# Smaller pieces between attention heads, another order of GpSimd's transfer requests, and casts placed elsewhere, in an attention and mixture-of-experts layer

**Trace summary.** How to read it: one execution, slowest core, us unless ns; L and a number is a source line. 1 busy time by engine, 2 the same in 40 slices (tenths; PEclk the granted TensorE clock), 3 DMA queues, 4 the chain that set the end, 5 groups by cost and what they waited for, 6 DMA issues and landing times.

```text
span 2662.4 us, 43071 instructions; the slowest of 8 cores (2595.3 to 2662.4 us)
## 1 busy us (share of the span) xinstructions
PE 1892.2 (71%) x16985; PEld 1264.6 (48%) x16985; DVE 775.5 (29%) x1603; ACT 451.1 (17%) x813; POOL 696.6 (26%) x796
## 2 busy tenths in 40 slices
PE   2895777885677600599779778788878788798840
PEld 1342444542354400575746736736637647557520
DVE  3235534435534320125212202202202102113124
ACT  0001344201333300120201201201101102102015
POOL 1110001101020113312334333334423434333241
PEclk9897666798666655799889889889989998898975
DMA  9999997999283995974965856947937828839657
GB/s 181 170 170 143 128 145 120 135 154 111 44 128 73 129 112 156 187 223 116 195 202 123 205 161 129 223 140 161 240 97 155 238 91 172 257 78 189 216 177 242
DMA packets 108661, 420.41 MB, mean 158 GB/s; under 512 B 44512, under 2 KB 46896, under 8 KB 96048
## 3 DMA queue, kind: packets, MB, share of 16 engines
q0 software_dynamic: 83888, 274.61, 59.7%
q1 hardware_dynamic: 24576, 143.03, 15.9%
HBM read 927.42 MB, written 184.81 MB: 418 GB/s over the span
## 4 chain that ended last, share of the span: by engine, by line
PE 47%; DMA 30%; DVE 8%; issue 8%; ACT 3%; POOL 2%; another core or an unknown queue 0%; DVEq 0%; SPq 0%; ACTq 0%; POOLq 0%
PE ps L776 19%; DMA w1A<-w1s,wi 14%; PE ps L748 13%; DMA b2s<-b,b2i 4%; DMA w1s<-w 4%; DMA xb<-x_comb 3%; PE ps L549 3%; PE ps L425 2%; DVE rc L839 2%; DMA idtab<-tokid_s,vi 2%; PE ps L571 1%; PE ps L468 1%; DMA idtab<-KT 1%; DMA W<-wv_s 1%; PE ps L504 1%
## 5 line engine op out<-in xcount | busy, mean ns | idle before, releaser
L748 PE MATMUL ps<-xTs,w1A 128*128 128x128 bf16 x10240 | 657.6, 230 | 176.2 <-DMA w1A<-w1s,wi 107.9
L748 PEld LDWEIGHTS ps<-xTs,w1A 128*128 128x128 bf16 x10240 | 635.1, 104 | 195.8 <-issue 193.6
L776 PE MATMUL ps<-w2B,hT 128*128 128x512 bf16 x2560 | 569.4, 385 | 86.5 <-DVE yst L1441 86.5
L776 PEld LDWEIGHTS ps<-w2B,hT 128*128 128x128 bf16 x2560 | 252.3, 99 | 397.1 <-issue 107.9
L1571 ACT ACTIVATE hT<-ps 128x512 bf16<-128x512 f32 x320 | 191.1, 597 | 1226.7 <-DVE ps L1425 1213.3
L1425 DVE TENSOR_TENSOR ps<-ps,b1s 128x512 f32<-128x512 f32 x320 | 223.5, 699 | 593.8 <-PE ps L748 420.4
L1441 DVE TENSOR_TENSOR yst<-ps,b2s 128x512 f32<-128x512 f32 x80 | 51.5, 686 | 526.6 <-PE ps L776 348.9
L1613 POOL DMA_DIRECT2D w1s<-w x128 | 63.5, 496 | 518.4 <-DMA w1s<-w 516.2
L1721 POOL DMA_INDIRECT w1A<-w1s,wi x112 | 110.6, 988 | 333.1 <-PE ps L748 306.1
L1730 POOL DMA_INDIRECT w2B<-w2s,w2i x112 | 110.8, 989 | 255.4 <-PE ps L776 229.6
L1536 ACT ACTIVATE Pt<-ps 128x384 bf16<-128x384 f32 x256 | 118.7, 489 | 256.9 <-PE ps L504 256.3
(11 more groups left out here) (233 smaller groups left out, 1548.5 us busy)
## 6 DMA issues: line engine op xcount, KB each, us to landing
w1s<-w POOLq DMA_DIRECT2D x128, 512.0 KB, 9.6
w2s<-w2B SPq DMA_DIRECT2D x32, 2048.0 KB
ys<-yst SPq DMA_DIRECT2D x40, 512.0 KB
xb<-x_comb POOLq DMA_DIRECT2D x42, 256.0 KB, 28.2
x_t<-x_comb SPq DMA_DIRECT2D x16, 512.0 KB, 6.6
x1s<-x_t SPq DMA_DIRECT2D x16, 512.0 KB, 10.0
w1A<-x1s SPq DMA_DIRECT2D x4, 2048.0 KB
out<-w1A SPq DMA_DIRECT2D x16, 512.0 KB
```

Of the source, the lines that this page charges most:

```text
L748: ins = t.matmul(PB[q % 4][:, fq * 128:(fq + 1) * 128], w1A[:, c * 8192 + (f8 * 8 + kc) * 128: c * 8192 + (f8 * 8 + kc) * 128 + 128], xTs[ ...
L776: ins = t.matmul(PB[bank + nh][:, :], hT[j][:, f * BT + u * 128: f * BT + u * 128 + 128], w2B[:, c * 8192 + f8 * 1024 + nh * 512: c * 8192 ...
```

**Starting point.**

| | before |
|---|---|
| time, median of 3 runs | 2665.82 us (2662.68 to 2674.96) |
| profiled execution | 2663.98 us, span 2662.4 us |
| cores, shortest to longest span | 2595.3 to 2662.4 us |
| TensorE matmuls busy | 1892.2 us, 71% |
| DMA queue of GpSimd (q0) | 274.61 MB, 59.7% of 16 engines' span |
| chain: L748 and L776 matmuls | 13% and 19% of the span |
| chain: DMA w1A<-w1s,wi | 14% |
| chain: DMA b2s<-b,b2i | 4% |
| chain: DMA w1s<-w (casts) | 4% |
| cast, median issue to landing | 9.6 us |

**Task.**

```python
# per sequence: 4096 tokens of width 1024
local = local_window_attn(x@wq, x@wk, x@wv)      # 16 heads, window 256
rem = latent_attn(x@wgq, pool(x@wgk), pool(x@wgv)) @ r_out_w
out = (sigmoid(gl) * local + sigmoid(gr) * rem) @ w_out
x = layernorm(x + out)                           # "x1"
lang = softmax(x @ lang_w.T + lang_b)
logits = x @ router_w.T + router_b + 0.1 * weights_of(lang)
top_p, top_i = top_k(softmax(logits), 2)         # 2 of 8 experts
h = gelu(x @ w1[e] + b1[e])                      # 1024 -> 4096
y = h @ w2[e] + b2[e]                            # 4096 -> 1024
x = layernorm(x + sum(top_p / sum(top_p) * y))
```

**Change tried.** Five things. The order of casts and scatters: `CA` says how many casts come before each of the first three scatters. Between heads, the output projection goes in four pieces, the x1 transposes and the router in two, each behind another head, and the copies and the norm move to other heads; the bf16 copy of x1 is made from the normalised rows, later. In group 1 the slots 1 and 2 no longer request foreign weights. GpSimd requests part by part: foreign first weights of a part, then a quarter of the own second weights; the next group's own first weights one part per slot in the second half; the output bias of a group's first slot before the group begins. The last two groups (`NST = 6`) are not copied back.

```diff
-CA = (42, 87, 99)
+CA = (46, 103, 120)
+NST = 6
+def foreign(s):
+    return s >= 2 * SG or (s >= SG + 3)
+def foreign_upto(s):
+    return sum(1 for k in range(s + 1) if foreign(k) and k % SG >= 1)
 # TensorE, attention
-            def out_proj(tc):
...
                 if tc >= 1:
                     t.wait_ge(s_x1t, tc)
                     t.wait_ge(v_nm1, tc)
-                    if tc >= 2:
-                        t.wait_ge(v_lg, tc if tc % 8 == 7 else tc - 1)
...
+                    t.wait_ge(v_lg, tc)
+            def out_quarter(k):
+                nh = k // 2
+                for kc in range(4 * (k % 2), 4 * (k % 2) + 4):
+                    ins = t.matmul(PB[6 + nh][:, :], combT[:, kc * 128:(kc + 1) * 128],
+                                   wo_t[:, kc * 1024 + nh * 512:kc * 1024 + nh * 512 + 512],
+                                   start=(kc == 0), stop=(kc == 7))
+                if k == 3:
+                    ins.then_inc(t_wo, 1)
+            def x1_half(tc, half):
...
+            def router_half(tc, half):
+                if half == 0:
+                    t.wait_ge(v_x1t, tc + 1)
+                    if tc in (4, 8, 12):
+                        t.wait_ge(v_pos, tc // 4)
+                else:
+                    t.wait_ge(s_x1t, tc + 1)
+                for kc in range(4 * half, 4 * half + 4):
                     ins = t.matmul(PB[7][:, 0:12], x1Tf[:, kc * 128:(kc + 1) * 128],
                                    lrw[:, kc * 12:(kc + 1) * 12], start=(kc == 0), stop=(kc == 7))
-                ins.then_inc(t_rt, 1)
+                if half == 1:
+                    ins.then_inc(t_rt, 1)
...
-                    if h == 0 and tc % 8 >= 2:
-                        x1_transposed(tc - 2)
-                    if h == 1 and tc in (6, 10, 14):
+                    if h in (1, 2) and tc % 8 >= 2:
+                        x1_half(tc - 2, h - 1)
+                    if h == 0 and tc in (6, 10, 14):
                         positions((tc - 6) // 4)
-                    if h == 3 and tc % 8 >= 2:
-                        router(tc - 2)
-                    if h == 4 and tc % 8 >= 1:
+                    if h in (4, 5) and tc % 8 >= 2:
+                        router_half(tc - 2, h - 4)
+                    if h == 3 and tc % 8 >= 1:
                         heads_transposed(tc - 1)
-                    if h == 7 and tc % 8 >= 1:
-                        out_proj(tc - 1)
+                    if 7 <= h <= 10 and tc % 8 >= 1:
+                        if h == 7:
+                            out_ready(tc - 1)
+                        out_quarter(h - 7)
 # TensorE, experts (the same for d_fB)
-                        if g >= 1 and j >= 1:
-                            t.wait_ge(d_fA[c], 16 * ((SG - 1) * (g - 1) + j))
+                        if j >= 1 and foreign(s):
+                            t.wait_ge(d_fA[c], 16 * foreign_upto(s))
 # ScalarE
-            def norm(tc):
+            def squares(tc):
                 s.wait_ge(v_nm1, tc + 1)
                 s.activation(combT[:, :], x1_tc[tc % 2][:, :], AF.Square, bias=ln_s[:, 1:2],
                              accum_out=ln_s[:, 2:3]).then_inc(s_sq, 1)
+            def deviation(tc):
                 s.wait_ge(s_sq, tc + 1)
...
             def normed(tc):
                 s.wait_ge(v_nmr1, tc + 1)
+                s.activation(x1_tc[tc % 2][:, :], x1_tc[tc % 2][:, :], AF.Identity, scale=ln_s[:, 4:5],
+                             bias=ln_s[:, 5:6]).then_inc(s_x1, 1)
+            def bf16_rows(tc):
+                s.wait_ge(s_x1, tc + 1)
                 if tc >= 1:
                     s.wait_ge(d_x1b, 16 * tc)
-                s.activation(x1bb[:, :], x1_tc[tc % 2][:, :], AF.Identity, scale=ln_s[:, 4:5],
-                             bias=ln_s[:, 5:6]).then_inc(s_x1b, 1)
-                s.activation(x1_tc[tc % 2][:, :], x1_tc[tc % 2][:, :], AF.Identity, scale=ln_s[:, 4:5],
-                             bias=ln_s[:, 5:6]).then_inc(s_x1, 1)
+                s.activation(x1bb[:, :], x1_tc[tc % 2][:, :], AF.Identity).then_inc(s_x1b, 1)
...
-                    if h == 1 and tc % 8 >= 2:
+                    if h == 0 and tc % 8 >= 2:
+                        bf16_rows(tc - 2)
+                    if h == 3 and tc % 8 >= 2:
                         x1_copy(tc - 2)
-                    if h == 8 and tc in (5, 9, 13):
+                    if h == 9 and tc in (5, 9, 13):
                         lang_exp((tc - 5) // 4)
-                    if h == 10 and tc % 8 >= 1:
-                        norm(tc - 1)
-                    if h == 12 and tc in (5, 9, 13):
+                    if h == 11 and tc in (5, 9, 13):
                         router_exp((tc - 5) // 4)
+                    if h == 12 and tc % 8 >= 1:
+                        squares(tc - 1)
                     if h == 13 and tc % 8 >= 1:
+                        deviation(tc - 1)
+                    if h == 15 and tc % 8 >= 1:
                         normed(tc - 1)
 # GpSimd
+            def own_second(gr, c, k):
+                n = (4 * c + k) * NE + gr
+                g.indirect_dma_start(w2B[:, c * 8192 + k * 2048:c * 8192 + (k + 1) * 2048], None, w2_rows,
+                                     bass.IndirectOffsetOnAxis(ap=whf[:, n:n + 1], axis=0),
+                                     bounds_check=bc_wf, oob_is_err=False).then_inc(d_wB[c], 16)
...
+            def first_weights(sl, c):
+                g.wait_ge(t_h, 8 * (sl - 1) + 2 * (c + 1))
+                g.indirect_dma_start(w1A[:, c * 8192:(c + 1) * 8192], None, w1s,
+                                     bass.IndirectOffsetOnAxis(ap=wi[:, c * NSLOT + sl:c * NSLOT + sl + 1], axis=0),
+                                     bounds_check=bc_w, oob_is_err=False).then_inc(d_fA[c], 16)
+            def second_weights(sl, c):
+                gr = min(sl // SG, NST)
+                g.wait_ge(t_s2, 4 * NSUB * (sl - 1) + 4 * (NSUB - 1) + c + 1)
+                g.indirect_dma_start(w2B[:, c * 8192:(c + 1) * 8192], None, w2s[0:gr * 512, :],
+                                     bass.IndirectOffsetOnAxis(ap=w2i[:, c * NSLOT + sl:c * NSLOT + sl + 1], axis=0),
+                                     bounds_check=bc_p[gr], oob_is_err=False).then_inc(d_fB[c], 16)
...
             first_biases(0)
+            second_bias(0)
             g.wait_ge(v_wh, 2)
             for gr in range(NE):
                 last = gr * SG + SG - 1
                 for j in range(1, SG):
-                    own_second(gr, j - 1)
-                    if gr >= 1:
-                        first_weights(gr * SG + j)
+                    for c in range(4):
+                        if foreign(gr * SG + j):
+                            first_weights(gr * SG + j, c)
+                        own_second(gr, j - 1, c)
                 if gr + 1 < NE:
                     ids(gr + 1)
-                    for c in range(4):
-                        g.wait_ge(t_h, 8 * last + 2 * (c + 1))
-                        own_first(gr + 1, c)
-                    tokens(gr + 1)
                 for j in range(SG):
                     sl = gr * SG + j
-                    second_bias(sl)
-                    if j + 1 < SG:
-                        if gr >= 1:
-                            second_weights(sl + 1)
-                    elif gr + 1 < NE:
-                        first_biases(gr + 1)
+                    if j >= 1:
+                        second_bias(sl)
+                    for c in range(4):
+                        if j + 1 < SG and foreign(sl + 1):
+                            if c == 0:
+                                g.wait_ge(d_ws, 64 * min(gr + 1, NST))
+                            second_weights(sl + 1, c)
+                        if c == 0 and j < 4 and gr + 1 < NE:
+                            g.wait_ge(t_h, 8 * last + 2 * (j + 1))
+                            own_first(gr + 1, j)
+                    if gr + 1 < NE:
+                        if j == 1:
+                            tokens(gr + 1)
+                        elif j == 2:
+                            first_biases(gr + 1)
+                if gr + 1 < NE:
+                    if gr < NST:
                         g.wait_ge(d_ws, 64 * (gr + 1))
-                        g.wait_ge(t_s2, 4 * NSUB * (last + 1))
+                    g.wait_ge(t_s2, 4 * NSUB * (last + 1))
+                    second_bias(last + 1)
 # SyncE
-                for c in range(4):
-                    y.wait_ge(d_wB[c], 64 * (gr + 1))
-                    y.dma_start(w2s[(4 * gr + c) * 128:(4 * gr + c) * 128 + 128, :],
-                                w2B[:, c * 8192:(c + 1) * 8192]).then_inc(d_ws, 16)
+                if gr < NST:
+                    for c in range(4):
+                        y.wait_ge(d_wB[c], 64 * (gr + 1))
+                        y.dma_start(w2s[(4 * gr + c) * 128:(4 * gr + c) * 128 + 128, :],
+                                    w2B[:, c * 8192:(c + 1) * 8192]).then_inc(d_ws, 16)
```

(60 more changed lines are left out.)

**Effect.** Run time went down by 8.4%.

| | before | after |
|---|---|---|
| time, median (4 runs each) | 2670.39 us (2662.68 to 2701.37) | 2452.88 us (2440.64 to 2462.88) |
| ratio | | 0.9163, 95% interval 0.9078 to 0.9249 |
| profiled span | 2662.4 us (core 5) | 2439.1 us (core 3) |
| start of the experts | 1061.5 us | 978.4 us |
| experts, first to last matmul | 1497.9 us | 1355.4 us |

The spans differ by 223.3 us: 83.1 us before the experts, 142.5 us in them, and 2.3 us the other way behind them. In some experiments one die was disturbed in most runs; those are given without a ratio, and cores of the other die are compared. The first four experiments ran on one chip and the last two on another, where the kernel before took 2638.3 and 2652.72 us (medians of comparable runs); each ratio is against the kernel before on the same chip.

The account below looks back on a forecast made before the run. Bounds: TensorE and partners waiting for each other in the heads, GpSimd's queue before the experts, the transfer queue's order in them. Casts 55 + second half 75 + first half 105 + heads 15 = 250 us off 2666: 2416 us, between 2350 and 2500.

Parts of the forecast that it names:

- The casts: Between attention and experts: 21 casts moved into GpSimd's idle waits let the last scatter begin at about 942 us, minus 55 us.
- The heads: Attention: pieces between heads fill some of TensorE's 58 us idle per 220 us; minus 15 us for both halves.
- as feared: Attention heads: short blocks may keep TensorE's clock at its lower level.
- The experts' first half: Experts: weight requests no longer stand behind 4 MB of second weights; 90 instead of 105 us in seven groups, minus 105 us.
- The second half: Experts: late output bias makes most of 86.5 us TensorE idle; asked for a group ahead, it goes, minus 75 us.
- a bias wait that turns into one for second weights: Experts, part of the slower case: TensorE waits for second weights instead of the bias; no size of its own.
- its strongest way to the other side: Whole kernel: transfers already the limit, first halves stay 105 us, heads eat most cast gain; about 2680 us, slower 0.02.
- 28 us lost in the heads: Attention, part of the slower case: heads at the low clock lose 2 us per tile of 14.

Follow-up runs that it names:

- The first four experiments: Kernel before with casts alone (0.9811) or heads alone (0.9929); changed kernel with the late bias (cores 0 to 3 median 2368.9 us); changed kernel measured again (0.924).
- the last two: Changed kernel with the first half's old request order (2534.69 us, one comparable run); changed kernel with all groups copied and all requests back (2444.4 and 2441.46 us).
- a kernel with the new order that moves more data: Changed kernel with all eight groups copied to HBM and group 1's slots 1 and 2 requesting foreign weights again: 2444.4 and 2441.46 us.

**Why the prediction was right, and where it was off.**

**The outcome and its main cause.** The kernel went from 2670.39 to 2452.88 us, ratio 0.9163; 2416 us were forecast, between 2350 and 2500. The main cause is the order of GpSimd's requests. Two parts of it were shown alone. With the three cast counts changed alone the kernel before became 50 us faster. With the first half's old order put back alone, cores 0 to 3 of the changed kernel took 61 us more (medians, on two chips; on one chip 47 us more than a kernel with the new order that moves more data), and TensorE's wait for foreign first weights was 115.0 instead of 62.0 us on core 0. Together that is about half of the 218 us; the pieces between the heads gave 19 us, and the two copies left out some 27 us by the traces. The rest lies mostly in the experts' second halves, 45 us shorter: there TensorE's wait behind the late output bias fell from 86.5 to 13.1 us, and that this is the order too is argued, for that order was not put back alone. By place, the experts hold 142.5 us of the 223.3 us between the two profiled spans and what lies before them 83.1 us.

**The casts (55 us expected): right.** The reasoning was that the 21 casts which held back the last scatter could run in GpSimd's idle waits, and that the scatter would begin at about 942 us. With the cast counts alone changed the kernel took 0.9811 of before, 50 us less (30 to 71), and the last scatter began at 932 us instead of 997 us, 58 us sooner if measured from the last output projection.

**The heads (15 us expected): right in size.** The reasoning was that the output projection, the transposes and the router, cut into pieces between the heads, fill some of TensorE's idle time. Alone they gave a ratio of 0.9929, 19 us (7 to 30). They did fill idle time: TensorE's wait for the masked scores fell from 68.6 to 41.1 us. Part was given back to the clock, as feared. The output projection of one tile, before in one block and after in four pieces:

```profile
796.91 5.23 PE L549 MATMUL ps<-wo_t,combT 128*128 128x512 bf16 x16 [0.69 <-DVE combT L910]
```

```profile
789.31 1.87 PE L568 MATMUL ps<-wo_t,combT 128*128 128x512 bf16 x4 [0.56 <-DVE lg L964]
791.70 1.89 PE L568 MATMUL ps<-wo_t,combT 128*128 128x512 bf16 x4
794.12 1.56 PE L568 MATMUL ps<-wo_t,combT 128*128 128x512 bf16 x4
795.97 1.04 PE L568 MATMUL ps<-wo_t,combT 128*128 128x512 bf16 x4
```

The pieces sum to 6.36 us against 5.23 us. The granted clock was 0.50 in the first two (the lower level, 1.2 GHz), 0.65 in the third and 1.00 in the fourth (2.4 GHz); in the block before it was 0.68. A tile still shortened, from 27.84 us between projections (740.91 to 824.43 us, three tiles) to 27.11 us (735.21 to 816.53 us), and from the first projection to the last the two halves of attention shortened from 210.3 and 201.4 us to 203.0 and 193.4 us, 15 us in all.

**The experts' first half (105 us expected): right in the sum, less so in its parts.** It was argued that the requests would stop holding TensorE, and that 94 us of transfers would then set a floor of about 90 us, instead of 105 us, in each of seven groups. Summed over groups 1 to 7 the first halves of the slowest core went from 729.7 us (102.8, 105.0, 105.2, 102.2, 107.0, 103.0, 104.5) to 630.0 us (94.5, 90.7, 92.5, 95.5, 91.5, 87.6, 77.7), 99.7 us less. Two misses cancel in that: the five groups that are still copied to HBM gave 57.5 us where 75 were booked, the two without a copy 42.2 us where 30 were booked. Group 3's took 92.6 us with the transfer engines 0.90 busy, on another core 85.6 us at 0.96. That the transfers are the floor is borne out by a group without the copy to HBM: that other core's last first half takes 73.2 us, TensorE busy in all of it; and with the copy put back group 7 took 89.5 us instead of 76.2 us (core 0). About 63 us of the 99.7 are the order, by the first halves of core 0 with the old one put back; the two copies left out are some 27 us by core 0 with and without them, although with all copies and requests back two runs (2444.4 and 2441.46 us) were 0.926 of before on their chip, against 0.924 without on another.

The Trainium skill, page "DMA: Bandwidth & Descriptors", section "Two DMAs through the same engine are not ordered", says that within one queue of one transfer engine descriptors start in order. The traces agree in effect: with four requests of 1 MB ahead TensorE waited up to 14.8 us at a time for foreign first weights, with one ahead up to 6.4 us.

**The second half (75 us expected): the term that was mis-sized.** The bias of the first slot landed late, and 75 us were booked for its wait. Groups 1 to 7 gave 44.9 us: from 587.3 us (84.9, 86.7, 85.3, 88.9, 85.0, 85.2, 71.3) to 542.4 us (76.8, 78.5, 79.5, 79.2, 78.1, 79.0, 71.3). The bias wait did go, 73.4 us of it, but the prediction took all of that as gain. TensorE now waits for foreign second weights, 25.5 us on the slowest core and 35.9 us on core 5. The prediction had named this, a bias wait that turns into one for second weights, only in its strongest way to the other side, and put nothing for it in the sum. (That way was priced at about 2680 us; its own terms, 28 us lost in the heads against 55 us won by the casts, give about 2639 us.) The second half of group 3, after:

```profile
1625.10 0.99 POOL L1773 DMA_INDIRECT w2B<-w2s,w2i  x1 [2.46 <-PE ps L809]
1626.36 1.00 POOL L1742 DMA_INDIRECT xg<-x1b,idg  x1 [0.27 <-issue]
...
1631.44 1.00 POOL L1742 DMA_INDIRECT xg<-x1b,idg  x1 [0.27 <-issue]
1632.71 1.00 POOL L1758 DMA_INDIRECT b2s<-b,b2i  x1 [0.27 <-issue]
1633.98 1.00 POOL L1773 DMA_INDIRECT w2B<-w2s,w2i  x1 [0.27 <-issue]
1635.24 0.99 POOL L1718 DMA_INDIRECT w1A<-w1s,wh  x1 [0.27 <-issue]
1636.50 0.99 POOL L1773 DMA_INDIRECT w2B<-w2s,w2i  x1 [0.27 <-issue]
...
1646.91 19.90 PE L809 MATMUL ps<-w2B,hT 128*128 128x512 bf16 x80 [5.19 <-DMA w2B<-w2s,w2i]
```

GpSimd spends 1626.36 to 1632.44 us on five token requests, asks for slot 3's first part only then, puts 2 MB of own first weights behind it and the second part behind those; TensorE goes on with that part 10 us after its request, and has stood for 5.19 us. It is the fault that the change removes elsewhere, in a smaller size. No run moved these requests, so their cost is read from the trace, not shown by removal.

Its reason was wrong, too: the prediction had the bias wait go because the bias is asked for a group ahead. With the bias asked for at the end of the group's own first half instead, TensorE's wait was the same 13.2 us. What remains is where the bias stood before: requested 8.5 us into group 3's second half, behind 8 MB of own first weights and five token requests, which the change spreads over the second half. Whether the late request or the 8 MB ahead of it made the wait stays open, for neither was put back alone.

**The sum.** 250 us were forecast and 218 us measured. On the slowest cores the second halves gave 30 us less than forecast and the first halves 5 us less, while what lies before the experts gave 83.1 us instead of the 70 us of casts and heads.

**What to carry to other kernels.**

Read a late small transfer from its queue: what was requested just before it, and how large is it? In a shared queue, put each request right behind the event that frees its target, and cut the large ones so that no more than one stands ahead. When one wait is removed, look for the next request that lands with little time to spare before booking the whole wait as gain; and fill an engine's idle wait with work that must be done anyway before looking at the busy engines.

**What the runs showed of the hardware.**

- TensorE's idle time that the profile calls issue, between matmuls of the experts' first half, differs by the die: in one run of the changed kernel 73.9 and 76.5 us on cores 5 and 7, and 9.5 us on core 0. In the profile before it was 65.2 us on core 5 and 4.4 us on core 3. In the profile after, cores 0 to 3 have the most of it (63.1 to 86.2 us) and cores 4 to 7 the least (2.7 to 8.4 us), and with the first half's old order it was 102.1 to 146.9 us on cores 4 to 7. Its cause stays open. It matters for the result: on cores with little of it, core 3 before and core 5 after, the experts went from 1469.8 us (1057.2 to 2527.0) to 1285.1 us (974.1 to 2259.2), 184.7 us less, where the slowest cores won 142.5 us. By the medians of the dies with little and with much of it the experts won 177 us (1455.3 to 1278.2) and 135 us (1490.0 to 1355.4).
- The same four matmuls of 512 columns took 1.87 us as the first piece, at a granted clock of 0.50 like the 9.3 us before it, and 1.04 us as the fourth, at 1.00. Cut into pieces, the projection of a tile took 1.1 us more (6.36 against 5.23 us).
- A copy of 8 MB from SBUF to HBM on SyncE's queue slowed a half in which GpSimd's queue loads weights by about 13 us (76.2 to 89.5 us), and the transfer engines were 0.90 instead of 0.78 busy in it.
- An indirect request keeps GpSimd for 1.0 us, and the next begins 0.27 us later: five token requests in a row delayed the request for second weights behind them by 6.3 us.
